# A softmax-weighted 3x3 filter on one Trainium2 core: coefficients stored as full rows once a half image, and a scan that squeezes two groups of four rows before it gathers two

## The chip, the cores and the metric

The kernel is written for one Trainium2 chip and runs on one of its cores. The metric is the device time of one execution in microseconds (us), the median of several runs. Engines are called as in the profile: PE (TensorE matmul), PEld (its weight load), DVE (VectorE), ACT (ScalarE), POOL (GpSimd), SP (SyncE, which here only issues DMAs).

## The reference

The input x is 4 images of 256 channels by 256 x 256 pixels, float32. For each pixel nine weights are computed from x, and the nine neighbours are summed with them:

```python
compressed = jnp.einsum('bchw,oc->bohw', x, w_comp)            # 256 -> 64 channels
logits = lax.conv_general_dilated(compressed, w_gen, window_strides=(1, 1), padding='SAME', ...) + b_gen   # 64 -> 9, 3x3
kw = jax.nn.softmax(logits, axis=1)
kw = kw.reshape(B, H, W, K, K) * _hamming2d()
kw = kw / (kw.sum(axis=(-1, -2), keepdims=True) + 1e-08)
kw = jnp.transpose(kw, (0, 3, 4, 1, 2)).reshape(B, KK, H, W)
xp = jnp.pad(x, ((0, 0), (0, 0), (pad, pad), (pad, pad)), mode='reflect')
for i in range(K):
    for j in range(K):
        agg = agg + xp[:, :, i:i + H, j:j + W] * kw[:, i * K + j][:, None]
return x + (x - agg)
```

## The kernel before, in words

Each image goes through two stages, and all engines go through the same list of stages: scan 0, scan 1, scan 2, blend 0, scan 3, blend 1, blend 2, blend 3.

**The scan** makes the nine softmax weights of an image. It has 8 units of 32 rows. A unit is 8 groups of four rows (the code says quad, and `QUADS` is 8). For each quad PE *squeezes* (line 411: 256 channels to 64, odd and even rows side by side in two halves of the array's columns, into bank `squeeze_ps[k % 2]`), ACT copies the result into `squeezed` (line 573), and PE *gathers* it (line 425: products with the 3x3 taps, summed in PSUM). PE squeezes quad k and then gathers quad k-1. Once a unit PE shifts sums sideways (line 443), DVE adds bias, takes the maximum and subtracts it (lines 651 to 678), ACT takes the exponential (line 549, placed in ACT's order after the copy of a unit's last quad and ahead of the copies of the next unit), DVE divides (lines 681 to 690), PE flips the result (line 454) and ACT copies it out and stores it to `planes` in DRAM (lines 557 to 565). The shift of a unit stands in the next unit after the squeeze of quad 5, the flip one unit further after the squeeze of quad 2. The scan's units are a hardware loop (line 483) except for the first two.

**The refining** is POOL's alone. It turns a chunk of `planes` (half the rows, half the columns of an image; four chunks an image) into filter coefficients split in three bf16 parts (`pieces`), 30 steps a chunk, each waited for, and stores them to `coefs` in DRAM (line 934, eight DMAs a chunk). Its slowest part is the reciprocal, a power in eight pieces (line 875). Chunks 0 to 5 (images 0 and 1) are refined at once during scans 1 and 2, two more chunks at once in scan 3. The other eight are dealt out in the blends: the generator `chunk` yields between steps, and POOL takes three yields for each strip.

**The blend** filters an image in 32 strips of 8 rows, each in 7 groups of columns (six of 42 columns, a last of 4). SP and ACT load a strip of x (line 316), SP loads its coefficient rows into `kw_strip` (line 338, four buffers, asked for three strips ahead). For a group PE *spreads* the coefficients (line 500, two groups ahead), DVE masks them into a band (lines 754 and 758) and transposes x (line 767), PE multiplies (line 515) into one of four banks, and ACT copies the bank into `out_rows` (line 618). POOL adds the two rows that neighbouring strips share (line 944) and stores (line 308), in this order for a strip: carry of the left half, two refining yields, store of the lower half, carry of the right half, store of the upper half, one refining yield. There are three `out_rows` buffers. A buffer is strip number within the image modulo 3, so at the border between two images strip 0 takes the buffer of strip 30, two strips back. ACT waits for that buffer's store to land before it copies into it.

Strips 0 to 3 and 28 to 31 of a blend are written out. The 24 between are a loop of 12 that runs twice on PE, ACT, DVE and SP:

```python
with eng.Fori(0, (STRIPS - 2 * SLOTS) // LOOP_STRIPS) as m:      # line 279
    for j in range(SLOTS, SLOTS + LOOP_STRIPS):
        strip(m, j)
```

## Time and profile before

| what | value |
|---|---|
| median of 3 runs | 2344.3 us (2341.08 to 2345.82) |
| the profiled execution | 2339.57 us, its span 2337.8 us |
| PE busy | 2172.8 us, 93% |
| DVE, ACT, POOL busy | 1479.3, 986.2, 1414.4 us |
| moved by DMA | 859.26 MB, 368 GB/s over the span |
| granted TensorE clock, mean | 0.97 |

The span is the time from the first to the last instruction of the profiled execution; its own device time is 1.8 us more. The profiled execution is 4.7 us under the median of the runs. Busy shares are means over stages that have different limits, so the stages are read apart below.

### The profile page before, as it was taken

The page shows a single profiled execution, that of the slowest core. Times are in us where ns is not written, and L with a number is a line of the kernel's source. Part 1 is how long each engine was busy: PE and PEld are TensorE (multiplying, and loading weights), DVE is VectorE, ACT ScalarE, POOL GpSimd, SP SyncE. Part 2 cuts the span into 40 slices and gives each one's busy share as a digit, 9 for nine tenths or more (in the row PEclk, how much of TensorE's full clock was granted, in tenths as well). Part 3 has the DMA queues.
Part 4 walks back from the last instruction along what each step waited for, and adds up shares of the span by engine and source line. Part 5 has one row for each costly group of instructions (what it writes and reads, how often), then busy time and mean ns, then how long its engine had stood idle before and what let it go on. Part 6 is the DMA issues. An engine that isn't in the chain of part 4 may idle for free. (4 is left out here: it accounts for less than half of the span.)

```text
span 2337.8 us, 47211 instructions
## 1 busy us (share of the span) xinstructions
PE 2172.8 (93%) x15040; PEld 1740.4 (74%) x15040; DVE 1479.3 (63%) x2651; ACT 986.2 (42%) x2145; POOL 1414.4 (61%) x1368
## 2 busy tenths in 40 slices
PE   8999999999899899999989889888889998998998
PEld 3555555555598899945569889788788897998997
DVE  1333434444687788723467777676767786887886
ACT  1222222222255555612235445445445564565565
POOL 1000499969879873439608994871989994343333
PEclk9999999999899999999999989999999999999999
DMA  9999999999899999999989999999999999999998
GB/s 388 353 343 352 363 362 364 375 344 367 271 362 377 394 358 412 415 423 376 354 269 361 373 399 321 316 371 354 353 358 409 383 397 382 376 412 403 375 412 324
DMA packets 273419, 859.26 MB, mean 368 GB/s; under 512 B 25520, under 2 KB 35360, under 8 KB 240448
## 3 DMA queue, kind: packets, MB, share of 16 engines
q1 hardware_dynamic: 114112, 420.88, 48.5%
q0 software_dynamic: 78720, 292.09, 32.1%
q10 hardware_dynamic: 80384, 143.68, 18.0%
q8 instruction: 116, 1.90, 0.3%
q14 instruction: 87, 0.71, 0.1%
HBM read 564.49 MB, written 292.03 MB: 366 GB/s over the span
## 5 line engine op out<-in xcount | busy, mean ns | idle before, releaser
L515 PE MATMUL bank<-band,shared 128*128 128x140 f32 x9728 | 1327.7, 288 | 101.5 <-ACT out_rows L618 94.3
L515 PEld LDWEIGHTS bank<-band,shared 128*128 128x128 f32 x9728 | 1300.4, 195 | 137.5 <-ACT out_rows L618 78.8
L618 ACT COPY out_rows<-bank 128x420 f32<-128x420 f32 (+1 forms) x1792 | 790.6, 468 | 710.8 <-PE bank L515 442.7
L767 DVE STREAM_TRANSPOSE shared<-x_rows 128x768 f32<-128x768 f32 (+1 forms) x896 | 794.6, 887 | 0.2 <-issue 0.2
L754 DVE TENSOR_TENSOR band<-bank,const_sb 128x420 f32<-128x420 f32 x768 | 439.2, 572 | 318.7 <-PE bank L500 293.6
L411 PE MATMUL bank<-x_rows,comp_sb 128*64 128x512 f32 x2048 | 497.9, 607 | 13.3 <-DMA x_rows<-x 12.9
L308 POOL DMA_DIRECT2D out<-out_rows x256 | 191.3, 747 | 368.5 <-ACT out_rows L618 314.3
L944 POOL TENSOR_TENSOR out_rows<-out_rows 128x504 f32<-128x504 f32 x248 | 318.5, 1284 | 148.8 <-ACT out_rows L618 141.8
L573 ACT COPY shared<-bank 128x512 f32<-128x512 f32 x256 | 149.7, 585 | 595.2 <-PE bank L411 580.1
L875 POOL TENSOR_TENSOR norm<-norm,const_sb 128x16 f32<-128x16 f32 (+3 forms) x128 | 372.9, 2913 | 7.0
L425 PEld LDWEIGHTS bank<-gen_sb,shared 128*128 128x128 f32 x2048 | 250.2, 191 | 163.3 <-issue 144.4
L500 PE MATMUL bank<-kw_strip,spread_sb 128*128 128x420 bf16 (+1 forms) x896 | 299.4, 335 | 32.9 <-issue 15.2
L425 PE MATMUL bank<-gen_sb,shared 128*128 128x108 f32 x2048 | 285.8, 283 | 0.0
L411 PEld LDWEIGHTS bank<-x_rows,comp_sb 128*64 128x64 f32 x2048 | 125.3, 136 | 188.7 <-issue 158.8
L702 DVE TENSOR_TENSOR shared<-bank,shared 128x27 f32<-128x27 f32 x120 | 16.6, 180 | 318.4 <-PE bank L425 318.4
L818 POOL DMA_DIRECT2D raw<-planes x16 | 9.7, 608 | 249.5 <-DMA planes<-map_rows 247.1
L849 POOL TENSOR_TENSOR weighed<-raw,const_sb 128x135 f32<-128x135 f32 (+1 forms) x144 | 68.6, 491 | 116.3 <-DMA raw<-planes 101.1
L500 PEld LDWEIGHTS bank<-kw_strip,spread_sb 128*128 128x128 bf16 x896 | 99.1, 111 | 37.7 <-issue 19.9
L934 POOL DMA_DIRECT2D coefs<-pieces x128 | 91.6, 722 | 6.7 <-POOL pieces L925 5.4
L651 DVE TENSOR_TENSOR logits<-bank,shared 128x288 f32<-128x288 f32 x64 | 26.3, 453 | 109.5 <-PE bank L443 109.5
L714 DVE COPY shared<-bank 128x405 f32<-128x405 f32 (+1 forms) x128 | 72.9, 570 | 30.4 <-PE bank L425 30.3
L681 DVE TENSOR_REDUCE total<-logits 128x64 f32<-128x576 f32 x32 | 24.1, 753 | 39.9 <-ACT logits L549 39.9
(47 smaller groups left out, 790.9 us busy)
## 6 DMA issues: line engine op xcount, KB each, us to landing
x_rows<-x SPq DMA_DIRECT2D x256, 1024.0 KB, 7.9
out<-out_rows POOLq DMA_DIRECT2D x248, 1024.0 KB, 13.7
x_rows<-x SPq DMA_DIRECT2D x256, 512.0 KB, 13.5
x_rows<-x ACTq DMA_DIRECT2D x256, 512.0 KB, 11.2
kw_strip<-coefs SPq DMA_DIRECT2D x120, 80.0 KB
planes<-map_rows ACTq DMA_DIRECT2D x96, 96.0 KB, 6.6
kw_strip<-coefs SPq DMA_DIRECT2D x120, 55.0 KB
out<-out_rows POOLq DMA_DIRECT2D x4, 1280.0 KB, 13.9
```

What stands on the lines that cost most here:

```text
L308: queue.dma_start(dst, out_rows[j % OUT_BUFS][:, :, lo:hi, :].rearrange("p c y w -> p c (y w)"))\
L411: last = nc.tensor.matmul(squeeze_ps[half][odd * COMP:(odd + 1) * COMP, :], comp_sb[:, c, :], tiles[q][:, c, row:row + 3:2, :], start=c == ...
L425: last = nc.tensor.matmul(gather_ps[par][wh][:, yy * JK:yy * JK + PAIR_TAPS], squeezed[k % 2][:, pair, wh, :], gen_sb[:], start=yy == 0, s ...
L500: last = nc.tensor.matmul(dst, spread_sb[:, j * SR % K, :], src, start=True, stop=True, skip_group_check=True)
L515: last = nc.tensor.matmul(o[:, :, b * ZC:b * ZC + cols], turned[r][:, b, c * P:(c + 1) * P], band[r][:, b, :, 0:cols], start=True, stop=Tr ...
L573: nc.scalar.copy(squeezed[k % 2][:], squeeze_ps[k % 2][:].rearrange("p (y w eo) -> p y eo w", y=2, eo=WH))\
L618: nc.scalar.copy(out_rows[buf][:, c, :, t * GROUP_COLS:t * GROUP_COLS + cols], blend_ps[(2 * (j * GROUPS + t) + c) % OUT_BANKS][:, 0:OR * ...
L754: nc.vector.tensor_tensor(band[r][:].rearrange("p b y z -> p b (y z)"), o.rearrange("p b y z -> p b (y z)"), mask.unsqueeze(1).to_broadcas ...
L767: nc.vector.transpose(turned[(j * GROUPS + t) % RING][:, 0:n].rearrange("p b c -> p (b c)"), bass.AP(x_rows[j % SLOTS], PAD + t * GROUP_CO ...
L875: last = nc.gpsimd.tensor_tensor(n1[:, part], n0[:, part], number("-1", part.stop - a), ALU.pow)
L934: nc.gpsimd.dma_start(dst[:, to * KK:(to + end - i) * KK], mine[:, i * KK:end * KK])\
L944: nc.gpsimd.tensor_tensor(mine, mine, out_rows[(s - 1) % OUT_BUFS][:, :, SR:OR, cols], ALU.add).then_inc(carried, 1)
```

## The change

The order of the stages and the arithmetic stay. These things change:

- In the scan PE squeezes quads k and k+1 and then gathers quads k-2 and k-1. `squeezed` has four buffers for two, the two PSUM banks stay, and each squeeze now waits for the copy of the quad two back. The flip stands after the squeeze of quads 2 and 3, the shift after the squeeze of quads 6 and 7.
- The blend has no loop: all 32 strips are written out on every engine, and buffers and waits count strips and groups through the whole program. So `out_rows` goes on in turn from one image to the next.
- In a blend that follows a blend PE spreads the first two groups of the next image ahead of the last multiplications of this one.
- `kw_strip` has three buffers for four; the rows of strip s+3 are asked for once the spreads of strip s are done (before: those of strip s-1).
- `pieces` is as wide as the image. A chunk of left columns stores nothing and ends five yields earlier; the chunk of right columns behind it stores both as rows of 256 columns. So 64 DMAs for 128, in the same eight shapes. Three intermediate results of the reciprocal move from `norm` into rows of `coef` that are free then.

The core of the diff:

```diff
+SQUEEZED = 4
-KW_BUFS = 4
-KW_AHEAD = KW_BUFS - 1
-LOOP_STRIPS = SLOTS * OUT_BUFS
+SPREADS_AHEAD = 2
+KW_BUFS = 3
...
-    pieces = sb("pieces", [P, PARTS * KK, CHUNK], bf16)
-    norm = sb("norm", [P, 4, CHUNK])
+    pieces = sb("pieces", [P, PARTS * KK, W], bf16)
+    norm = sb("norm", [P, CHUNK])
...
+            if img or not isinstance(it, int) or it > 0 or k >= 2:
+                pe.wait_ge(squeeze_copied, img * IMAGE_QUADS + it * QUADS + k - 1)
...
-            for k in range(QUADS):
+            for k in range(0, QUADS, 2):
                 squeeze(img, it, k)
+                squeeze(img, it, k + 1)
                 if flips and k == 2:
                     flip(*flips)
-                if shifts and k == 5:
+                if shifts and k == 6:
                     shift(*shifts)
                 if k:
+                    gather(img, it, k - 2)
                     gather(img, it, k - 1)
...
-            every_strip(pe, strip)
+            first, end = step_of(img * STRIPS), step_of((img + 1) * STRIPS)
+            if before[0] != "blend":
+                for g in range(first, first + SPREADS_AHEAD):
+                    spread(g)
+            for g in range(first, end):
+                if g + SPREADS_AHEAD < end or after[0] == "blend":
+                    spread(g + SPREADS_AHEAD)
+                multiply(g)
...
+                if strip + KW_BUFS in ahead:
+                    sp.wait_ge(spreaded, step_of(strip + 1))
+                    load_kw(strip + KW_BUFS)
...
-            if n:
-                pool.wait_ge(coefs_stored, 16 * coef_stores(n))
+            if wc == 0 and n:
+                pool.wait_ge(coefs_stored, 16 * coef_stores(img, ht - 1))
...
+            if wc < len(CHUNK_COLS) - 1:
+                return
             for rows in COEF_ROWS:
...
-                        nc.gpsimd.dma_start(dst[:, to * KK:(to + end - i) * KK], mine[:, i * KK:end * KK])\
+                        nc.gpsimd.dma_start(dst[:, to * KK:(to + end - i) * KK], pieces[rows, i * KK:end * KK])\
```

PE, the second half of a scan unit before: squeeze (L411) and gather (L425) in turn, the shift (L443) between the squeeze of quad 5 and the gather of quad 4, then the loop's branch (L483).

```order
L440 ISA
L443 MATMUL bank<-shared,const_sb 128x288 x2
L419 REGISTER_ALU
L425 MATMUL bank<-gen_sb,shared 128x108 x4
L411 MATMUL bank<-x_rows,comp_sb 64x512 x4
L419 REGISTER_ALU
L425 MATMUL bank<-gen_sb,shared 128x108 x4
L411 MATMUL bank<-x_rows,comp_sb 64x512 x4
L419 REGISTER_ALU
L425 MATMUL bank<-gen_sb,shared 128x108 x4
L483 REGISTER_ALU
L483 COMPARE_AND_BRANCH
```

The same place now; squeeze is L380, gather L394, shift L412, the branch L455.

```order
L376 REGISTER_ALU
L380 MATMUL bank<-x_rows,comp_sb 64x512 x4
L376 REGISTER_ALU
L380 MATMUL bank<-x_rows,comp_sb 64x512 x4
L409 ISA
L412 MATMUL bank<-shared,const_sb 128x288 x2
L390 REGISTER_ALU
L394 MATMUL bank<-gen_sb,shared 128x108 x8
L455 REGISTER_ALU
L455 COMPARE_AND_BRANCH
```

The shift has moved behind the unit's last squeeze, with only two gathers between it and the unit's end, and squeezes and gathers stand in pairs.

PE at the end of the blend's loop before: spread (L500), multiply (L515), and the branch (L279) back to strip 4 of the written text.

```order
L500 MATMUL bank<-kw_strip,spread_sb 128x420
L509 REGISTER_ALU
L511 ISA
L515 MATMUL bank<-band,shared 128x10x4
L511 REGISTER_ALU
L515 MATMUL bank<-band,shared 128x10x4
L279 REGISTER_ALU
L279 COMPARE_AND_BRANCH
L500 MATMUL bank<-kw_strip,spread_sb 128x420
```

PE at the start of blend 0 now (spread is L474, multiply L488); it goes on like this through all strips.

```order
L412 MATMUL bank<-shared,const_sb 128x288 x2
L474 MATMUL bank<-kw_strip,spread_sb 128x420 x3
L488 MATMUL bank<-band,shared 128x10x14 x6
L474 MATMUL bank<-kw_strip,spread_sb 128x420
L488 MATMUL bank<-band,shared 128x10x14 x6
```

No branch and no register arithmetic is left in the blends.

## Rows read from the trace of the kernel before

**Rows 1.** Page, part 1: busy time, share of span, instructions by engine.

```profile
PE 2172.8 (93%) x15040; PEld 1740.4 (74%) x15040; DVE 1479.3 (63%) x2651; ACT 986.2 (42%) x2145; POOL 1414.4 (61%) x1368
```

**Rows 2.** Stage table: PE, PEld, DVE, ACT, POOL; then PEclk, DMA share, GB/s.

```profile
409.00:610.00 201.00, 201.00 (x1104) 103.56 (x1104) 86.18 (x213) 48.66 (x88) 177.40 (x168) 1.00 0.99 360
1595.00:1981.00 386.00, 344.16 (x2663) 334.43 (x2662) 287.21 (x448) 197.24 (x449) 294.08 (x291) 0.95 1.03 374
1981.00:2326.00 345.00, 330.38 (x2649) 323.20 (x2648) 285.61 (x448) 198.85 (x447) 126.80 (x126) 0.99 1.00 390
```

**Rows 3.** Timeline of PE, end of the third scan: start, length, work, idle before.

```profile
...
609.29 1.14 PE L425 MATMUL bank<-gen_sb,shared 128*128 128x108 f32 x8
610.36 1.94 PE L411 MATMUL bank<-x_rows,comp_sb 128*64 128x512 f32 x8
612.23 2.04 PE L425 MATMUL bank<-gen_sb,shared 128*128 128x108 f32 x16
617.21 0.86 PE L454 MATMUL bank<-const_sb,probs 128*96 128x128 f32 x6 [2.95 <-DVE probs L690]
...
```

**Rows 4.** Timeline of PE's weight loads inside one squeeze.

```profile
...
104.82 0.14 PEld L411 LDWEIGHTS bank<-x_rows,comp_sb 128*64 128x64 f32 x2 [0.28 <-issue]
105.25 0.14 PEld L411 LDWEIGHTS bank<-x_rows,comp_sb 128*64 128x64 f32 x2 [0.29 <-issue]
...
```

**Rows 5.** Timelines of PE, DVE, ACT: the softmax chain of one unit.

```profile
...
102.23 1.31 PE L443 MATMUL bank<-shared,const_sb 128*128 128x288 f32 x4
...
108.22 0.76 DVE L678 TENSOR_TENSOR logits<-logits,top 128x576 f32<-128x576 f32 x1
...
109.75 0.69 ACT L549 ACTIVATE logits<-logits 128x576 f32<-128x576 f32 x1
...
111.84 0.83 DVE L690 TENSOR_TENSOR probs<-logits,scale 128x288 f32<-128x288 f32 x2
...
```

**Rows 6.** Waits of the whole run; then the longest such wait in ACT's timeline.

```profile
ACT logits L549 <- DVE logits L678: 15.2, 7, 3.9
...
314.98 0.68 ACT L549 ACTIVATE logits<-logits 128x576 f32<-128x576 f32 x1 [3.90 <-DVE logits L678]
...
```

**Rows 7.** Timeline of PE where the blend's loop is run a second time.

```profile
...
811.94 1.59 PE L515 MATMUL bank<-band,shared 128*128 128x140 f32 x12
...
819.34 0.53 PE L500 MATMUL bank<-kw_strip,spread_sb 128*128 128x420 bf16 x1 [5.25 <-DVE band L754]
...
2161.53 0.53 PE L500 MATMUL bank<-kw_strip,spread_sb 128*128 128x420 bf16 x1 [6.17 <-issue]
...
```

**Rows 8.** Timeline of PE: the narrow last group, once a strip.

```profile
...
1497.07 0.18 PE L500 MATMUL bank<-kw_strip,spread_sb 128*128 128x40 bf16 x1
...
1507.26 0.18 PE L500 MATMUL bank<-kw_strip,spread_sb 128*128 128x40 bf16 x1
...
```

**Rows 9.** Timelines of ACT and PE at two borders between blends.

```profile
...
1606.22 1.75 ACT L618 COPY out_rows<-bank 128x420 f32<-128x420 f32 x4 [10.00 <-DMA out<-out_rows]
...
1606.88 3.14 PE L515 MATMUL bank<-band,shared 128*128 128x140 f32 x12 [5.74 <-ACT out_rows L618]
...
1989.20 2.19 ACT L618 COPY out_rows<-bank 128x420 f32<-128x420 f32 x5 [7.42 <-DMA out<-out_rows]
...
```

**Rows 10.** Groups by line: count | busy us, mean ns | idle before, releaser.

```profile
L875 POOL TENSOR_TENSOR norm<-norm,const_sb 128x16 f32<-128x16 f32 (+3 forms) x128 | 372.9, 2913 | 7.0
L944 POOL TENSOR_TENSOR out_rows<-out_rows 128x504 f32<-128x504 f32 x248 | 318.5, 1284 | 148.8 <-ACT out_rows L618 141.8
...
L573 ACT COPY shared<-bank 128x512 f32<-128x512 f32 x256 | 149.7, 585 | 595.2 <-PE bank L411 580.1 <-PE bank L425 15.0
...
L934 POOL DMA_DIRECT2D coefs<-pieces x128 | 91.6, 722 | 6.7 <-POOL pieces L925 5.4 <-issue 1.3
```

**Rows 11.** Loads of coefficient rows: who waited for them (us, times).

```profile
...
  PE bank L500: 4.3, 5
...
```

**Rows 12.** Timeline of POOL at its first store of output.

```profile
...
641.01 1.49 POOL L308 DMA_DIRECT2D out<-out_rows  x2 [6.15 <-ACT out_rows L618]
```

More of the change, by code:

```diff
@@ L64 @@
 STRIPS = H // SR
+STEPS = STRIPS * GROUPS
 KW_PITCH = W
@@ L268, in schedule @@
             else:
-                blend(img, after, before[1] if before[0] == "scan" else None)
+                blend(img, before, after)
     def blends_before_scan(img):
         return sum(stage == "blend" for stage, _ in order[:order.index(("scan", img))])
-    def every_strip(eng, strip):
-        for j in range(SLOTS):
-            strip(0, j)
-        with eng.Fori(0, (STRIPS - 2 * SLOTS) // LOOP_STRIPS) as m:
-            for j in range(SLOTS, SLOTS + LOOP_STRIPS):
-                strip(m, j)
-        m, j0 = divmod(STRIPS - SLOTS, LOOP_STRIPS)
-        for j in range(j0, j0 + SLOTS):
-            strip(m, j)
@@ L355, in scan @@
             if after[0] == "blend":
-                for j in range(KW_AHEAD):
-                    first_kw(after[1], j)
+                for j in range(KW_BUFS):
+                    load_kw(after[1] * STRIPS + j)
             for q in range(SLOTS):
@@ L514, in multiply, with blend @@
                 for b, cols in enumerate(blocks_of(t)):
                     last = nc.tensor.matmul(
-                        o[:, :, b * ZC:b * ZC + cols], turned[r][:, b, c * P:(c + 1) * P],
-                        band[r][:, b, :, 0:cols], start=True, stop=True, skip_group_check=True)
+                        o[:, :, b * ZC:b * ZC + cols], turned[g % RING][:, b, c * P:(c + 1) * P],
+                        band[g % RING][:, b, :, 0:cols], start=True, stop=True, skip_group_check=True)
                 last.then_inc(blended, 1)
-        def blend(img, after, finish):
-            if finish is not None:
-                shift(finish, UNITS - 1)
+        def blend(img, before, after):
+            if before[0] == "scan":
+                shift(before[1], UNITS - 1)
@@ L525, in blend @@
             pe.wait_ge(spread_ready, 1)
-            for t in range(2):
-                spread(img, 0, 0, t)
-            def strip(m, j):
-                for t in range(GROUPS):
-                    if t + 2 < GROUPS:
-                        spread(img, m, j, t + 2)
-                    elif not is_last(m, j):
-                        spread(img, m, j + 1, t + 2 - GROUPS)
-                    multiply(img, m, j, t)
-                    if finish is not None and in_first(m) and (j, t) == (1, 2):
-                        flip(finish, UNITS - 1)
-            every_strip(pe, strip)
+            first, end = step_of(img * STRIPS), step_of((img + 1) * STRIPS)
[6 more added lines that the diff above has]
+                multiply(g)
+                if before[0] == "scan" and g == first + GROUPS + 2:
+                    flip(before[1], UNITS - 1)
         pe.wait_ge(weights_in, 32)
@@ new lines, in collect, with blend @@
+                    .then_inc(collected, 1)
+        def blend(img, before, after):
+            ahead = strips_of(img, after)
+            for j in range(STRIPS):
+                strip = img * STRIPS + j
+                for t in range(GROUPS):
+                    collect(strip, t)
+                    if before[0] == "scan" and (j, t) == (0, 3):
+                        exponent(before[1], UNITS - 1)
+                    if before[0] == "scan" and (j, t) == (1, 4):
+                        map_out(before[1], UNITS - 1)
+                if strip + SLOTS in ahead:
+                    act.wait_ge(turned_up, step_of(strip + 1))
+                    load_quarters(act, strip + SLOTS, range(QUARTERS // 2, QUARTERS))
@@ L946, in blend @@
         def blend(img, steps):
-            pool.wait_ge(collected, COLLECTS_BEFORE + 2 * group(img, 1))
-            for part in range(STORE_PARTS):
-                store_rows(nc.gpsimd, img, 0, 0, part)
-            for s in range(1, STRIPS):
-                carry_rows(img, s, 0)
-                next(steps, None)
-                next(steps, None)
-                pool.wait_ge(collected, COLLECTS_BEFORE + 2 * group(img, s + 1))
-                store_rows(nc.gpsimd, img, *divmod(s, LOOP_STRIPS), 1)
-                carry_rows(img, s, 1)
-                pool.wait_ge(carried, CARRIES_BEFORE + img * CARRIES + 2 * s)
-                store_rows(nc.gpsimd, img, *divmod(s, LOOP_STRIPS), 0)
+            for strip in range(img * STRIPS, (img + 1) * STRIPS):
+                first = strip % STRIPS == 0
+                if not first:
+                    carry_rows(strip, 0)
+                    next(steps, None)
+                    next(steps, None)
+                pool.wait_ge(collected, CH * step_of(strip + 1))
+                store_rows(nc.gpsimd, strip, 1)
+                if not first:
+                    carry_rows(strip, 1)
+                    pool.wait_ge(carried, carries(strip, 1))
+                store_rows(nc.gpsimd, strip, 0)
```

293 lines of the change are left out of this document (125 added, 168 removed).

## The prediction

> **What bounds the kernel now.** I read the page first, then the table by stages, then the timelines of single places, since the busy shares are means over two kinds of stage. PE is busy 93% of the span [rows 1], and the stage table says why that is not the whole answer [rows 2]. In a scan under refining PE is busy in all of 201 us at full clock, at a DMA share of 0.99: the scan is PE's. In a blend it is not: blend 3, where POOL refines nothing, takes 345 us, blend 2, with three chunks, 386 us, both with PE idle in part and a DMA share of 1.00 to 1.03. What a blend could take is read from an undisturbed strip: the narrow last group comes every 10.19 us [rows 8], so 32 strips are 326 us. Blend 3 loses 19 us against that, blend 2 60 us. The reader should see three kinds of loss there: PE waits for the branch of the loop [rows 7], PE waits for ACT, which waits for a store to land [rows 9], and POOL's own work, where three pieces of the power (2.9 us each), two carries (1.3 each) and two issues of stores (0.7, if they cost as much as those of line 934) come to about 13 us a strip, more than 10.19 [rows 10].
>
> **The scan's order.** From one squeeze to its gather is 1.87 us, from that gather to the next squeeze 1.07 [rows 3], so a quad is 2.94 us and two are 5.88. The pieces of a doubled group are in the trace. Inside a squeeze weight loads follow at 0.43 us [rows 4], four to a squeeze, so a second squeeze right behind the first adds 1.72. The 16 gathers in a row at the scan's end take 2.04 us where eight take 1.14 [rows 3], so a second gather adds 0.90. A pair of quads is then 1.87 + 1.72 + 1.07 + 0.90 = 5.56 us: 0.32 less, the price of two changes between the two kinds of work. 128 pairs in four scans give 41 us. The new wait of a squeeze for the copy two quads back costs nothing: the copy takes 0.6 us [rows 10], and behind it lie a second squeeze and two gathers. DMA has to bring the same bytes 5% faster at a share that is 0.99 already; blend 2 runs at 1.03 [rows 2], so it can, just.
>
> **What the later shift costs.** Before, the shift came after quad 5 of 8. Now it comes 2.9 us ahead of the unit's end (about 1.1 of its 1.31 us [rows 5], the rest overlaps, and two gathers). Behind it DVE needs until 108.98, 6.75 us after the shift's start, to subtract the maximum, and until 112.67, 10.44 us, to finish the weights [rows 5]. The exponential stands in ACT's order ahead of the copies of the next unit. Squeeze 2 of that unit starts 2.9 + 5.56 = 8.5 us after the shift and needs copy 0, which is 0.7 (exponential) and 0.6 (copy) behind the subtraction. So the subtraction may be done at 7.2 us. An undisturbed unit keeps that with 0.45 us to spare; the flip, at 12.0, has 1.6. Before, there were about 4 us to spare, and a late chain cost PE nothing. Late chains are in the trace: ACT waited for the subtraction 7 times, 15.2 us in all, 3.90 at the worst, counted from 7.5 us, all of them under refining or at a scan's end [rows 6]. What was hidden by that spare time now stops PE: 15.2 plus 0.3 for each is 17 us, and for the three waits near 4 us another 3 us at half clock. At the end of scans 2 and 3 the flip already waited 2.95 us [rows 3] behind two squeezes and gathers that stood between shift and flip; now only gathers stand there, 4 us less, twice: 8 us. The scans gain 41 - 17 - 3 - 8 = 13 us.
>
> The Trainium skill ("SBUF — State Buffer", section "SBUF: two separate sides") has a rule that speaks against this part of the change: a VectorE instruction with two SBUF inputs and a GpSimd instruction exclude each other for their whole length. The subtraction has two such inputs. If each of the four such steps of a chain met one power piece, a chain would be late in every unit under refining, which the trace does not bear out (7 late of 32); this is the slower rival below.
>
> **The loop of the blend.** At the second pass PE stood 5.25 us in blend 0 and 6.17 in blend 3, the first and last of four such stops, with "issue" or a DVE held in the same way as the releaser [rows 7]. After a stop of this length 12 multiplications take 3.14 us for 1.59 [rows 7, 9]: half clock, 1.2 for 2.4 GHz, and 1.6 us lost. So 7 us each, 28 in all. In blend 3 I take the whole 7. In the three others POOL and the stores catch up during such a stop, and what they would have been late for comes back elsewhere; I take half of 21, so 18 in all. The written-out code is longer, but strips 0 to 3 are written out already and run at the same pace.
>
> **The borders.** At the two borders ACT waited 10.00 and 7.42 us for a store to land, PE 5.74 in the first [rows 9]. Some of this is the buffer of strip 30 being taken again two strips later. With a distance of three, 10.2 us more pass before it is needed. Between nothing and 13 us (5.74 and its 1.6 of clock, and as much less at the second border as ACT's wait is shorter), I take 9, since stores were late here for other reasons too. Spreading ahead adds under 1 us.
>
> **Three coefficient buffers.** The rows of strip s+3 are asked for about 8 us later, still two strips (20 us) ahead. In the whole run PE waited 4.3 us for such loads [rows 11]. I take nothing; if the cover fails, at most a few times that.
>
> **Stores of coefficients.** 64 issues fewer at 0.72 us are 46 us of POOL [rows 10]. In the scans POOL is off the path: it waited 6.15 us for the first output [rows 12], and refining ends 17 us of issues earlier while blend 0 starts some 10 us earlier. In the blends four chunks lose five light yields each. These lay in strips where POOL had time anyway, and they gave it time to recover between the last heavy steps and the next chunk's power. So bounds of 10 us to either side; I take 0. Longer rows make the same bytes cheaper for DMA, which counts where its share is above 1. "DMA: Bandwidth & Descriptors" of the Trainium skill (section "Specifications") puts the line at 512 bytes, below which a write is read, changed and written back; rows of 252 and 260 bytes become 512, and this trace's rows give no price for it.
>
> **The sum.** -13 -18 -9 +0 = -40 us. The profiled execution, 2339.6, would become 2299.6; carried to the median of the runs, 2344.3 - 40 = 2304 us. The scan's part is safe in its mechanism and open in what it gives back; the blend's part the other way round.
>
> **The rivals.**
> - *Everything is kept* (0.15). The chain is late in few units, and nothing comes back in blends 0 to 2: -41 + 5 + 8 - 28 - 13 - 10 for cheaper stores = -79, so 2265 us. For it: the stops of PE in the loop are real idle time. Against it: blends 0 to 2 are limited by POOL and stores too.
> - *The scan gains nothing* (0.15). The 0.32 us belongs to the wait and register instructions and not to the change of kind, or it is eaten by the chain in full: the blend's -27 alone, 2317 us. Against it: the squeeze of an odd quad waits for no semaphore and starts as late.
> - *The blend gains nothing* (0.10). DMA at a share of 1.03 sets the blend, and idle time removed in one place returns in another: -13, 2331 us. For it: the DMA share stays above 1 in blend 2 although PE is idle 42 us there.
> - *Slower* (0.09). One mechanism: DVE's chain, now with 0.45 us to spare, is late in each of the some 18 units under refining. At the worst wait seen, 3.9 + 0.3 us, and 1.6 of clock, 18 units lose 104 us for the 20 taken above: 2304 + 84 = 2388 us. It decides from 60 / 18 = 3.3 us per unit.
>
> The forecast has the remaining 0.51, with a range of its own of 2285 to 2323.
>
> **How the numbers follow.** A measurement of this kernel cannot tell less than about 0.2%, 5 us, from no change. Faster: the forecast, the first two rivals and most of the third, 0.88. Slower 0.09, the same 0.03. The range of 2262 to 2335 holds the forecast and the three faster rivals up to their centres, and leaves out the slower one and the far side of the first.
>
> **What would show it.** In the profile after: pairs of quads every 5.56 us in scan 0, which should take about 11 us less than now; ACT's wait for the subtraction of the order of the 15 us and more, and for the first time PE waiting for ACT's copies in scans 1 to 3; no stop of PE at strip 16; strip 0 of blends 2 and 3 near 10.2 us; blend 3 near 331 us. The prediction is wrong if scan 0 keeps its 2.94 us a quad, if PE waits in undisturbed units, or if blends 0 to 2 stay at their old lengths with more waits for stores.

## The result, and the profile of the changed kernel

| kernel | median, us | runs | lowest to highest |
|---|---|---|---|
| before | 2344.55 | 20 | 2333.85 to 2350.05 |
| changed | 2330.48 | 20 | 2316.51 to 2353.03 |

The ratio is 0.9943, 95% interval [0.9928, 0.9957]: the change makes the kernel 14 us faster, where 40 were forecast. The time lies inside the wide range of 2262 to 2335, near its slow end, and outside the forecast's own of 2285 to 2323. One of the 20 runs of the changed kernel, 2353.03 us, lies over 1.5% above the fastest, counts as slow and is not in the ratio. The profiled execution of the changed kernel took 2316.51 us, the fastest of its 20 runs, and that of before 2339.57: read side by side, the two traces show 23 us and not the 14 of the medians. So the sizes of the terms are taken from medians of experiments below, and the traces are read for the places.

Part 1 of the page of the changed kernel: busy time, share of the span, instructions by engine.

```profile
PE 2128.8 (92%) x15040; PEld 1738.2 (75%) x15040; DVE 1470.2 (64%) x2647; ACT 993.8 (43%) x2145; POOL 1367.8 (59%) x1303
```

Against [rows 1], PE has lost 44 us of busy time and POOL 47. That is what the change was costed to remove on each (41 and 46). The time fell by a third of either.

The stage table of the changed kernel, in the order scan 0, 1, 2, 3, then blend 0, 1, 2, 3. Columns as in [rows 2]: stretch, its length, PE, PEld, DVE, ACT and POOL busy, granted clock, DMA share, GB/s.

```profile
9.80:200.90 191.10, 188.23 (x1074) 100.99 (x1074) 60.48 (x187) 46.93 (x83) 0.00 (x0) 1.00 0.98 386
200.90:401.00 200.10, 192.52 (x1107) 104.65 (x1106) 82.72 (x212) 48.30 (x88) 144.73 (x127) 0.99 0.95 365
401.00:614.70 213.70, 199.77 (x1132) 109.47 (x1132) 96.02 (x234) 49.97 (x91) 180.74 (x168) 0.97 0.97 356
980.50:1190.50 210.00, 192.34 (x1099) 105.14 (x1100) 73.77 (x201) 47.23 (x85) 110.75 (x101) 0.98 1.00 375
614.70:980.50 365.80, 339.28 (x2664) 330.05 (x2663) 291.99 (x459) 200.91 (x451) 229.09 (x221) 0.96 1.00 370
1190.50:1575.20 384.70, 344.09 (x2647) 332.80 (x2646) 292.79 (x459) 197.38 (x446) 277.25 (x260) 0.95 0.99 354
1575.20:1957.40 382.20, 340.74 (x2658) 331.69 (x2657) 287.17 (x448) 197.81 (x449) 288.55 (x283) 0.95 1.03 379
1957.40:2302.50 345.10, 330.18 (x2661) 321.86 (x2661) 285.24 (x448) 203.60 (x450) 126.84 (x126) 1.00 1.01 393
```

And of the kernel before, for scan 0, blend 1 and blend 3, cut in the same way:

```profile
9.40:210.80 201.40, 200.22 (x1080) 101.67 (x1080) 64.74 (x200) 47.31 (x84) 0.42 (x9) 1.00 0.93 364
1198.00:1595.70 397.70, 348.01 (x2664) 334.89 (x2663) 293.92 (x459) 195.97 (x449) 288.62 (x276) 0.94 0.99 350
1981.20:2325.90 344.70, 330.08 (x2645) 322.90 (x2645) 285.61 (x448) 198.63 (x447) 126.80 (x126) 0.99 1.00 390
```

Scan 0, where POOL refines nothing, gave 10.3 us. The other three scans together lost 6: cut in the same way they took 617.6 us before and take 623.8 now. Blend 1 gave 13 us, blends 0 and 2 between 3 and 4 each; blend 3, where 14 were expected, gave nothing.

**An undisturbed unit.** PE in scan 0 of the changed kernel (start, length, work):

```profile
29.06 3.65 PE L380 MATMUL bank<-x_rows,comp_sb 128*64 128x512 f32 x16
32.64 2.04 PE L394 MATMUL bank<-gen_sb,shared 128*128 128x108 f32 x16
34.61 3.65 PE L380 MATMUL bank<-x_rows,comp_sb 128*64 128x512 f32 x16
```

A pair of quads takes 34.61 - 29.06 = 5.55 us; 5.56 were put together from the pieces in [rows 3, 4].

**A unit with a late chain.** PE, ACT, DVE and POOL in scan 1 (in brackets the idle time before, and what ended it):

```profile
344.25 1.31 PE L412 MATMUL bank<-shared,const_sb 128*128 128x288 f32 x4
...
357.15 5.35 PE L380 MATMUL bank<-x_rows,comp_sb 128*64 128x512 f32 x16 [4.27 <-ACT shared L542]
...
374.13 1.31 PE L412 MATMUL bank<-shared,const_sb 128*128 128x288 f32 x4
```

```profile
355.94 0.68 ACT L518 ACTIVATE logits<-logits 128x576 f32<-128x576 f32 x1 [10.98 <-DVE logits L638]
356.53 1.05 ACT L542 COPY shared<-bank 128x512 f32<-128x512 f32 x2
```

```profile
346.46 4.05 DVE L618 TENSOR_TENSOR logits<-logits,shared 128x288 f32<-128x288 f32 x2
...
353.94 1.96 DVE L638 TENSOR_TENSOR logits<-logits,top 128x576 f32<-128x576 f32 x1
```

```profile
347.79 2.41 POOL L876 TENSOR_TENSOR weighed<-coef,pieces 128x1170 f32<-128x1170 f32 x1
350.28 2.23 POOL L878 TENSOR_TENSOR pieces<-weighed,const_sb 128x1170 bf16<-128x1170 f32 x1
352.59 2.70 POOL L880 TENSOR_TENSOR coef<-weighed,pieces 128x1170 f32<-128x1170 f32 x1
```

DVE and POOL in the next unit, where POOL is in the pieces of the power (line 832):

```profile
376.33 0.83 DVE L618 TENSOR_TENSOR logits<-logits,shared 128x288 f32<-128x288 f32 x2
...
380.12 0.76 DVE L638 TENSOR_TENSOR logits<-logits,top 128x576 f32<-128x576 f32 x1
```

```profile
375.65 6.40 POOL L832 TENSOR_TENSOR coef<-norm,const_sb 128x16 f32<-128x16 f32 x2
```

The reader should see one chain in the late unit, from POOL up to PE. DVE's two additions (line 618) take 4.05 us and the subtraction 1.96; in the next unit, beside the power, they take 0.83 us and 0.76. In the late unit the additions end at 350.51, just after POOL's 2.41 us instruction, and the subtraction ends at 355.90, just after the 2.70 us one (355.29). ACT has been standing at the exponential since 344.96 with the copies of the next unit behind it, and PE stands 4.27 us for the first of these. The stop also brings the clock down: the 16 matmuls of the next two squeezes take 5.35 us for 3.65, at a mean granted clock of 0.67. From one shift to the next it is 29.88 us instead of 23.84.

Who waited for whom in the whole run (us in total, times, longest):

```profile
ACT out_rows L582 <- DMA out<-out_rows: 186.6, 39, 11.6
PE bank L488 <- ACT out_rows L582: 98.6, 28, 9.0
PE bank L380 <- ACT shared L542: 15.9, 7, 4.3
PE bank L423 <- DVE probs L650: 12.8, 2, 7.9
```

The third line is new: PE waits for copies of the scan 7 times. Nine units take more than 23.84 us, by 22.8 us in sum; 1.2 of it falls in a unit whose chain is on time, where PE waits for x, so 21.6 are left for late chains. The fourth line is the flip at the end of scans 2 and 3: 12.8 us where it was 2.95 [rows 3] and 1.98. The second was 94.3 in 34 waits before, the first 162.5 in 32: the changed kernel waits more for stores of output, not less.

**Blend 3.** The two stops of PE that the forecast took out are gone. One strip across the border into blend 3 (the narrow group) of the changed kernel, then of the kernel before:

```profile
1955.91 0.18 PE L474 MATMUL bank<-kw_strip,spread_sb 128*128 128x40 bf16 x1
...
1966.10 0.18 PE L474 MATMUL bank<-kw_strip,spread_sb 128*128 128x40 bf16 x1
```

```profile
1977.91 0.18 PE L500 MATMUL bank<-kw_strip,spread_sb 128*128 128x40 bf16 x1
1994.64 0.18 PE L500 MATMUL bank<-kw_strip,spread_sb 128*128 128x40 bf16 x1
```

That is 10.19 us for 16.73. There is also no stop at strip 16. What stands in their place is a wait for coefficient rows in most strips from strip 8 on, 0.8 us in the mean (its sum in blend 3, then one of them in PE's timeline):

```profile
PE bank L474 <- DMA kw_strip<-coefs: 13.8, 18, 1.3
```

```profile
2129.00 0.37 PE L474 MATMUL bank<-kw_strip,spread_sb 128*128 128x420 bf16 x1 [1.03 <-DMA kw_strip<-coefs]
```

In the kernel before, PE waited for these loads 4.3 us in the whole run [rows 11].

### The profile page after: what moved, and what is told of

The parts are those of the page before. It is cut to its first block and busy times, and to the rows that moved or that the text cites. A ratio compares the mean times of both kernels' runs of the same rounds, so it can differ in the third digit from the quotient of the medians.

```text
span 2314.7 us, 41725 instructions
## 1 busy us (share of the span) xinstructions
PE 2128.8 (92%) x15040; PEld 1738.2 (75%) x15040; DVE 1470.2 (64%) x2647; ACT 993.8 (43%) x2145; POOL 1367.8 (59%) x1303
## 5 line engine op out<-in xcount | busy, mean ns | idle before, releaser
L488 PE MATMUL bank<-band,shared 128*128 128x140 f32 x9728 | 1319.7, 287 | 104.7 <-ACT out_rows L582 98.6
L488 PEld LDWEIGHTS bank<-band,shared 128*128 128x128 f32 x9728 | 1294.1, 194 | 136.7 <-issue 96.4
L582 ACT COPY out_rows<-bank 128x420 f32<-128x420 f32 (+1 forms) x1792 | 798.8, 467 | 682.8 <-PE bank L488 456.3
L380 PE MATMUL bank<-x_rows,comp_sb 128*64 128x512 f32 x2048 | 474.2, 606 | 37.4 <-DMA x_rows<-x 21.0
L832 POOL TENSOR_TENSOR coef<-norm,const_sb 128x16 f32<-128x16 f32 (+3 forms) x128 | 373.0, 2914 | 6.9
L380 PEld LDWEIGHTS bank<-x_rows,comp_sb 128*64 128x64 f32 x2048 | 138.2, 138 | 276.3 <-issue 238.2
L474 PE MATMUL bank<-kw_strip,spread_sb 128*128 128x420 bf16 (+1 forms) x896 | 299.1, 334 | 18.3 <-DMA kw_strip<-coefs 13.8
L394 PEld LDWEIGHTS bank<-gen_sb,shared 128*128 128x128 f32 x2048 | 240.6, 192 | 59.5 <-issue 52.7
L394 PE MATMUL bank<-gen_sb,shared 128*128 128x108 f32 x2048 | 254.0, 277 | 0.0
L474 PEld LDWEIGHTS bank<-kw_strip,spread_sb 128*128 128x128 bf16 x896 | 99.3, 111 | 25.1 <-DMA kw_strip<-coefs 19.2
L518 ACT ACTIVATE logits<-logits 128x576 f32<-128x576 f32 x32 | 21.9, 683 | 206.3 <-DVE logits L638 206.3
L423 PEld LDWEIGHTS bank<-const_sb,probs 128*96 128x96 f32 x192 | 20.5, 130 | 36.1 <-issue 22.9
## 6 DMA issues: line engine op xcount, KB each, us to landing
out<-out_rows POOLq DMA_DIRECT2D x248, 1024.0 KB, 12.8
```

What stands on the lines that cost most here:

```text
L380: last = nc.tensor.matmul(squeeze_ps[half][odd * COMP:(odd + 1) * COMP, :], comp_sb[:, c, :], tiles[q][:, c, row:row + 3:2, :], start=c == ...
L394: last = nc.tensor.matmul(gather_ps[par][wh][:, yy * JK:yy * JK + PAIR_TAPS], squeezed[k % SQUEEZED][:, pair, wh, :], gen_sb[:], start=yy ...
L474: nc.tensor.matmul(dst, spread_sb[:, strip % STRIPS * SR % K, :], src, start=True, stop=True, skip_group_check=True).then_inc(spreaded, 1)
L488: last = nc.tensor.matmul(o[:, :, b * ZC:b * ZC + cols], turned[g % RING][:, b, c * P:(c + 1) * P], band[g % RING][:, b, :, 0:cols], start ...
L582: nc.scalar.copy(out_rows[buf][:, c, :, t * GROUP_COLS:t * GROUP_COLS + cols], blend_ps[n % OUT_BANKS][:, 0:OR * GROUP_COLS].rearrange("p ...
L832: last = nc.gpsimd.tensor_tensor(n1[:, part], n0[:, part], number("-1", part.stop - a), ALU.pow)
```

## The experiments

The theories at the outset: *the parts are worth what the prediction says, but the coefficient stores cost*, against *idle time removed in one place comes back elsewhere because DMA is full*. Each ratio is to runs of the kernel before made beside it; "changed" is the changed kernel.

### Parts done alone or undone

**The loop alone.** The kernel before, with the 24 strips of the loop written out and nothing else:

```diff
-        with eng.Fori(0, (STRIPS - 2 * SLOTS) // LOOP_STRIPS) as m:
+        for m in map(Middle, range((STRIPS - 2 * SLOTS) // LOOP_STRIPS)):
```

> The kernel before with the blend's loop written out and nothing else changed: same scan, four coefficient buffers, three out_rows buffers with the old numbering, stores of coefficients a chunk. Theory D (DMA sets the blend; the stop at the branch was time in which DMA caught up, and comes back as waits): the stops of 5 to 7 us at strip 16 are gone, blend 3 stays within 3 us of its 343 us, the median falls by 6 us or less (ratio 0.997 to 1.000). Theory K (the stops are a gain, and the whole change lost it again by its third coefficient buffer): blend 3 falls by 7 us to about 336 us, the median by 15 us or more (ratio 0.994 or below).

Measured: 2329.5 us, ratio 0.9929 [0.9911, 0.9946], 17 us. Its blend 3 (stage row, then the wait for coefficient rows):

```profile
1968.70:2316.30 347.60, 330.72 (x2644) 322.56 (x2644) 285.26 (x448) 201.96 (x447) 126.82 (x126) 0.99 1.00 387
```

```profile
PE bank L503 <- DMA kw_strip<-coefs: 11.6, 14, 1.3
```

The term's size is right (18 forecast), its place is not: blend 3 takes 347.6 us for 344.7 although its stop is gone, and the gain lies in blends 0 to 2, 11 us in the traces, mostly in blend 1 (390.4 for 397.7).

**The scan's order undone** in the changed kernel:

```diff
-            for k in range(0, QUADS, 2):
+            for k in range(QUADS):
                 squeeze(img, it, k)
-                squeeze(img, it, k + 1)
...
-                if shifts and k == 6:
+                if shifts and k == 5:
```

> The changed kernel with the scan's old order (one squeeze, one gather, two buffers), all else as changed: the blend's parts alone. By the profile after, the scans gained about 4 us and the blends 20 in that one execution, the fastest of 20. Theory D: the blends' parts are worth about 10 us or less in the median (ratio 0.996 or above) and the scans' order the rest of the 14. Theory K: the same figure, since the third coefficient buffer is in it; blend 3 keeps its waits of about 1 us a strip for coefficient rows. If instead the scan's order is worth nothing or less in the median (its 42 us eaten by late chains), this kernel is as fast as the changed one or faster (ratio 0.994 or below).

Measured: 2332.43 us, ratio 0.9941 [0.9920, 0.9962], against 0.9943 for the changed kernel. The new order as it stands is worth nothing that can be told.

**The changed kernel again**, on another chip:

> The changed kernel as it is, run and profiled again beside the next three. Its 20 runs went from 2317 to 2353 us while the four kernels tried so far stayed within 5 to 13 us, and its profiled execution was the fastest of all. If the spread is in how DVE's chain meets POOL's steps, a slower execution shows it in the units of scans 1 to 3 (more units over 23.84 us) with blends as before; if it is in the blends, the scans take about 815 us together as in the first profile and blends 0 to 2 more than 1133 us. Either way the median should come out near 2330 us (ratio 0.993 to 0.995).

Measured: 2330.99 us, ratio 0.9948 [0.9925, 0.9971].

**Coefficients stored a chunk at a time as before**, first with four buffers of coefficient rows, then with three (without the last edit):

```diff
-            if wc < len(CHUNK_COLS) - 1:
-                return
...
-                        nc.gpsimd.dma_start(dst[:, to * KK:(to + end - i) * KK], pieces[rows, i * KK:end * KK])\
+                        nc.gpsimd.dma_start(dst[:, to * KK:(to + end - i) * KK], pieces[rows, i * KK:end * KK, 0:cols])\
...
-KW_BUFS = 3
+KW_BUFS = 4
```

> The changed kernel with four coefficient buffers again (rows of strip s+4 asked for after the spreads of strip s) and, to have the room, stores of coefficients a chunk as before (128 DMAs). Theory K: the waits of about 1 us a strip in blend 3 go, blend 3 falls from 343 us to about 330, and the median falls 10 us or more below the changed kernel's (ratio 0.990 or below). Theory D: blend 3 waits as long for x, for stores or for coefficient rows, stays within 3 us of 343 us, and the ratio stays at 0.993 or above.

> The changed kernel with three coefficient buffers but stores of coefficients a chunk as before (128 DMAs). It parts the 16 us between the changed kernel and the one with both undone. Theory B (the third buffer costs): as slow as the changed kernel, 2325 us or more (ratio 0.992 or above). Theory F (full rows in one burst cost, by delaying stores of output on the same queue or by moving POOL's steps against DVE's chain): as fast as with four buffers, 2318 us or less (ratio 0.989 or below).

Measured: 2314.7 us, ratio 0.9871 [0.9851, 0.9891], and 2311.18 us, ratio 0.9871 [0.9849, 0.9892]. So the fourth buffer is worth nothing, and storing full rows costs (0.9943 - 0.9871) x 2344.55 = 17 us.

**Both the scan's order and the stores undone**, with four buffers. What is left of the change is the written-out blend, the buffers that go on in turn, and the spreads ahead:

> The kernel before with only the written-out blend, the out_rows buffers counted through the program and the first two spreads of the next image ahead: old scan, four coefficient buffers, stores a chunk. Against the kernel before with the loop written out alone (2329.5 us, ratio 0.9929) it gives the worth of the borders. As predicted: 9 us less, 2320 us (ratio 0.989). If the stores are late there for want of DMA in any case: within 4 us of it (ratio 0.991 to 0.993).

Measured: 2322.98 us, ratio 0.9908 [0.9890, 0.9927]. Against the loop alone (0.9929) the borders are worth 5 us, with intervals that overlap; with the stores undone the scan's order is worth 0.9908 - 0.9871, that is 9 us.

### The late chain

**The exponential later.** In the changed kernel the exponential moves in ACT's order behind the copy of quad 1 of the next unit, the flip and the copying out of its result by two quads:

```diff
-                if flips and k == 2:
+                if flips and k == 4:
...
-                if maps and k == 3:
+                if exps and k == 1:
+                    exponent(*exps)
+                if maps and k == 5:
                     map_out(*maps)
-            if exps:
-                exponent(*exps)
```

> The changed kernel with the exponential placed in ACT's order after the copy of quad 1 of the next unit (not ahead of quad 0), the flip after quads 4 and 5 and the copies to planes after quad 5. The subtraction may then be 13 us behind the shift and not 7.2. Theory L (late chains, DVE held by POOL, eat half of the scan's gain): every unit takes 23.84 us, no PE wait for the copy in scans 1 to 3, scans 1 to 3 together some 22 us shorter than in the changed kernel, the median 15 to 23 us below the changed kernel's (ratio to the kernel before 0.985 to 0.988). Rival (DMA would have held the scans anyway): PE waits for x tiles instead and the ratio stays at 0.992 or above.

Measured: 2307.16 us, ratio 0.9847 [0.9827, 0.9868], 23 us under the changed kernel. A unit of scan 1 with a late chain, PE and ACT:

```profile
294.07 1.31 PE L412 MATMUL bank<-shared,const_sb 128*128 128x288 f32 x4
...
317.90 1.31 PE L412 MATMUL bank<-shared,const_sb 128*128 128x288 f32 x4
```

```profile
306.35 0.68 ACT L518 ACTIVATE logits<-logits 128x576 f32<-128x576 f32 x1 [4.98 <-DVE logits L638]
```

The exponential starts 12.3 us after the shift, later than in the unit shown above (11.7), and PE still comes to the next shift in 23.83 us. PE's wait for copies of the scan falls to 0.8 us. This is the loss that the prediction put at 20 us, and it can be had back. In the traces all of it lies in the scans, 789.2 us together for 814.9, while blends 0 to 2 take 1147.3 for 1132.7; the traced execution of the changed kernel is its fastest.

**The same with chunk-wise stores and four buffers:**

> All three: the exponential placed later, stores a chunk, four buffers. If the late chains and the third buffer with full rows are independent costs, the two gains of 23 and 16 us add to about 2291 us (ratio 0.977). If both are the same thing (the slow runs of the changed kernel are late chains), or if blend 3 and the ends of the others are held by DMA, it is near the kernel with the later exponential alone, 2303 to 2308 us (ratio 0.983 to 0.985).

Measured: 2302.69 us, ratio 0.9834 [0.9802, 0.9866]. Beside the later exponential alone (0.9847) the old stores add 3 us, where they gave 17 by themselves: these two do not add.

### The missing yields

**Five empty yields put back** into the chunk of left columns; the stores stay full rows:

```diff
             if wc < len(CHUNK_COLS) - 1:
+                for _ in COEF_ROWS:
+                    yield
                 return
```

> The changed kernel with five empty yields at the end of each chunk of left columns, so that POOL's refining steps lie in the same strips as before; the stores of full rows as changed. The stores of full rows cost 18 us against stores a chunk (ratio 0.995 against 0.987). Theory P (the five light yields gave POOL time to recover between heavy steps; without them it is late for more stores): back to 2311 to 2318 us (ratio 0.986 to 0.989). Theory Q (the burst of twice the bytes on the queue that also stores the output is what costs): stays at 2326 us or more (ratio 0.992 or above).

> The changed kernel with five empty light yields in the chunk of left columns, run again because its six runs lay in two groups, near 2294 and near 2314 us. If the missing yields are the cause, the median is again 20 to 30 us under the changed kernel's 2330, whichever group a run falls in; if the six runs were luck, it comes near 2325.

Measured: 2305.7 us, ratio 0.9817 [0.9778, 0.9856], and on another chip 2300.15 us, ratio 0.9860 [0.9829, 0.9892]. The edit adds only empty steps to POOL's order and saves 30 and 19 us by the ratios. Blends 0, 1 and 2 of the second:

```profile
612.90:975.00 362.10, 336.99 (x2663) 327.50 (x2661) 292.37 (x459) 200.02 (x451) 229.25 (x221) 0.97 0.99 376
1186.00:1557.30 371.30, 337.72 (x2647) 327.13 (x2646) 292.73 (x459) 197.91 (x446) 277.40 (x260) 0.96 0.99 364
1557.30:1930.00 372.70, 341.97 (x2658) 330.87 (x2656) 288.15 (x448) 194.88 (x448) 289.02 (x283) 0.96 1.03 389
```

They are 3.7, 13.4 and 9.5 us shorter than in the changed kernel, the scans the same in sum. In the trace of the first run, 2314.58 us, blends 0 to 2 are 17 us shorter and the scans 17 us longer. What the yields do is seen on POOL in blend 0, where the first chunk ends (line 882) and the next begins (line 805). The changed kernel, then the one with the yields:

```profile
727.19 1.26 POOL L902 TENSOR_TENSOR out_rows<-out_rows 128x504 f32<-128x504 f32 x1
728.41 2.08 POOL L882 TENSOR_TENSOR pieces<-coef,const_sb 128x1134 bf16<-128x1134 f32 x1
730.57 0.49 POOL L805 TENSOR_TENSOR weighed<-raw,const_sb 128x135 f32<-128x135 f32 x1
```

```profile
727.72 2.09 POOL L882 TENSOR_TENSOR pieces<-coef,const_sb 128x1134 bf16<-128x1134 f32 x1
730.10 0.74 POOL L286 DMA_DIRECT2D out<-out_rows  x1 [0.30 <-POOL pieces L882]
730.87 1.30 POOL L904 TENSOR_TENSOR out_rows<-out_rows 128x520 f32<-128x520 f32 x1
732.47 0.74 POOL L286 DMA_DIRECT2D out<-out_rows  x1 [0.30 <-POOL out_rows L904]
733.23 1.28 POOL L904 TENSOR_TENSOR out_rows<-out_rows 128x504 f32<-128x504 f32 x1
734.45 0.74 POOL L286 DMA_DIRECT2D out<-out_rows  x1
```

With the yields POOL brings stores and carries of two strips one after the other, down to 737.6, and only then begins the next chunk. Without them it goes on with the next chunk at once, and PE stands at 752.34 for a store that is late:

```profile
752.34 3.14 PE L488 MATMUL bank<-band,shared 128*128 128x140 f32 x12 [4.38 <-ACT out_rows L582]
```

In the kernel with the yields PE has no such stop from 737 to 801. Over the whole trace PE waits 98.6 us for the copies into `out_rows` in the changed kernel, and 79.9 and 80.7 in the two traces with the yields.

**A yield after each of the eight stores** instead of after each row group, nothing for the left chunk:

```diff
                             .then_inc(coefs_stored, 16)
-                yield
+                        yield
```

> The changed kernel with a yield after each of the eight stores of full rows and not after each group of rows, so that the burst is spread over eight yields for five; the chunk of left columns without its five yields, as changed. Theory Q (burst): a part of the 18 us comes back, 2315 to 2323 us (ratio 0.988 to 0.991). Theory P (missing light yields): little, 2325 us or more (ratio 0.992 or above).

Measured: 2327.45 us, ratio 0.9937 [0.9909, 0.9965]. Spreading the burst of stores gives nothing that can be told, and neither do three more light yields behind the chunk of right columns. What the runs above put back with profit are the light yields behind the chunk of left columns.

### DMA out of the way

Both kernels with three quarters of the lower halves' stores left out, so that the output lacks three rows of eight; changed and before, one run each:

```diff
-        hi = SR // 2 if not part else SR + 1 if j == STRIPS - 1 else SR
+        hi = SR // 2 if not part else SR // 2 + 1
```

> The changed kernel with only one of the four rows of each strip's lower half stored: the output lacks three rows of eight, and DMA has about a fifth less to move in a blend. Theory D (blend 3 is held by DMA's rate): its waits of about 1 us a strip go, and blend 3 takes 326 to 329 us for 345. Rival (held by PE, POOL or the order of waits): it stays above 338 us. Blends 0 to 2 tell what is POOL's: what is left above 326 us there is not DMA's.

> The kernel before with the same rows left out. With DMA out of the way the stop at the loop's branch should be worth what the prediction took for it, and the buffer numbering at the borders too: blend 3 takes 326 us and 7 to 8 for the branch and up to 5 for its first strip, 333 to 339 us, where the changed kernel without these rows takes 326 to 329. If blend 3 is the same in both, the stop costs nothing even then.

Measured: 2246.55 and 2278.27 us. Blend 3 of the two, and the loop's stop in the second:

```profile
1907.00:2233.40 326.40, 326.40 (x2661) 321.94 (x2659) 285.24 (x448) 203.39 (x449) 126.53 (x126) 1.00 0.99 334
```

```profile
1931.00:2265.50 334.50, 328.50 (x2645) 322.54 (x2645) 285.58 (x448) 199.58 (x447) 126.47 (x126) 0.99 0.96 324
```

```profile
2101.35 0.53 PE L500 MATMUL bank<-kw_strip,spread_sb 128*128 128x420 bf16 x1 [4.74 <-issue]
```

Once there is less to move, blend 3 of the changed kernel runs at the undisturbed pace (326 us, as worked out from [rows 8]), and the stop costs the kernel before its 8 us. With all stores both take 345. So in blend 3 the stop is real, and it was hidden behind DMA. The DMA share does not tell this: it is 0.99 in the changed kernel with fewer stores too. The rate does, 334 GB/s there for 393 with all stores.

### The two mendings together

The later exponential and the five yields, in one kernel:

> The changed kernel with both mendings at once: the exponential, the flip and the copying out of the maps moved later as in the run with the later exponential, and five empty light yields put back into the chunk of left columns. Theory: the two losses lie in different stages (late chains in scans 1 to 3, missing light yields in blends 0 to 2), so the units come at 23.84 us and scans 0 to 3 take about 790 us, while the blends take some 1460 to 1475: about 2285 us, and faster than either mending alone (2307 and 2306). Rival: idle time taken out of one place comes back in another because DMA is at a share above 1 in the blends; then it stays at 2300 to 2306 us.

Measured: 2279.74 us (2276.04 to 2297.6, 6 runs), ratio 0.9765 [0.9731, 0.9798] against 2335.78 us of the kernel before in the same session. By the ratios that is 42 us under the changed kernel and 55 under the first. Alone the two give 23 and 19 to 30, and they add as far as the intervals tell. Only the scans' part is seen in the trace, whose execution was the slowest of the six, 2297.6 us: there the scans take 790.9 us for 814.9, but blends 0 to 2 take 1139.5 for 1132.7. Of the kernels run here this one has the lowest median.

## Why the prediction was wrong in size

By the ratios, the change comes apart like this (us; the ratios above times 2344.55, each row against the one before it):

| step | forecast | measured | kernel that shows it |
|---|---|---|---|
| loop written out | -18 | -16.6 | loop alone, 0.9929 |
| buffers in turn, spreads ahead | -9 | -4.9 | both undone, 0.9908 |
| the scan's order | -13 | -8.7 | chunk-wise stores, 0.9871 |
| third buffer for the fourth | 0 | 0 | three buffers, 0.9871 |
| full rows, five yields fewer | 0 | +16.9 | the changed kernel, 0.9943 |
| sum | -40 | -13.4 | |

Each measured ratio is known to some 0.002, 5 us.

**The step that failed is the last of the table.** The prediction said of the five light yields that "they gave it time to recover between the last heavy steps and the next chunk's power", and then took 0 between bounds of 10 us. The mechanism was named and not priced, and the bound was too small: 17 us net, and 19 to 30 for the yields alone. The working had what was needed. In a heavy strip POOL needs 13 us for a pace of 10.19 by the prediction's own sum [rows 8, 10], so by this estimate it falls behind by about 3 us a strip. Three `out_rows` buffers take up only so much of that. In the fence above the stores and carries of two strips, with nothing between, take 737.6 - 730.1 = 7.5 us of the 20.4 that two strips have, so they can clear 13 us of it. Taking those away puts one chunk's backlog on top of the next one's: that is how I read the 18 to 19 us by which PE's waits for copies into `out_rows` differ. The 46 us of issues saved (POOL is busy 47 us less) buy little, since POOL's sum was not the limit.

What the full rows give by themselves is seen at the same spacing of steps: with the yields back the ratio is 0.9817 or 0.9860 for 0.9871 with chunk-wise stores, so 3 to 13 us faster. "DMA: Bandwidth & Descriptors" of the Trainium skill (section "Specifications") says that a write below 512 bytes costs DMA a read as well. The runs agree in sign, with intervals that overlap, and can't tell it from the 64 issues saved on POOL.

**The scan** was right in its mechanism, and to the hundredth in its unit: 5.55 us a pair. Of its takings-back, the late chains cost 21.6 us in the trace where 17 and 3 were put, and the flips at the ends of scans 2 and 3 cost 7.9 us more than before where 8 were put. PE also waits 8.3 us for tiles of x in scan 3 where it waited 2.3, which was in no term. In the traces all four scans took 819.0 us and take 814.9. The forecast -13 stands against -9 with chunk-wise stores and nothing with full rows. Why the order gives less together with the full rows isn't settled.

"SBUF — State Buffer" of the Trainium skill (section "SBUF: two separate sides") says that a VectorE instruction with two SBUF inputs and a GpSimd instruction that reads SBUF exclude each other for the whole instruction. The late unit above agrees: additions of 0.83 us end just behind POOL's instruction of 2.41 us, a subtraction of 0.76 us just behind one of 2.70.

POOL's power does not agree, and there the measurement decides. It reads `norm` and a constant in SBUF, and the next unit above has the same additions and subtraction at full speed beside it. In the whole trace DVE has 192 such instructions in the softmax chains (lines 618, 632, 638, 650). Of these 48 overlap no POOL instruction but the power, and none is more than 0.04 us above the median of its line. Of the 64 that overlap another POOL instruction, 34 are more than 0.15 us above it, the worst 2.25. In the trace of before it is 0 of 46 and 37 of 73. So the prediction looked at the wrong instruction when it weighed its slower rival by a chain that meets power pieces: what lengthens their steps is POOL's other work, its long additions and multiplications above all. The rival put 18 units late by the worst wait; PE waited in seven.

**The loop** was right as a sum, 17 us by the medians for 18, and wrong in its parts. "In blend 3 I take the whole 7" failed: blend 3 gave 0, since DMA at 387 to 393 GB/s holds it at 345 us and more. In the traces, which are 9.6 us apart in all, blends 0 to 2 gave the 11 that were put there. A hint against the 7 stood in [rows 2]: blend 3 had the highest rate of the three stages, 390 GB/s.

"Runtime: NRT & Kernel Launch" of the Trainium skill (section "Instruction fetch mechanics") says that a taken branch outside the window fetched ahead makes the engine wait for its code. The stops agree (4.74 us here, 5.25 and 6.17 in [rows 7]), and with the loop alone written out none of them is left.

**The borders**: strip 0 of blend 3 comes at 10.19 us, as said; the sum is 5 us by medians for 9, within what the runs can tell. **The third buffer** is 0, as said.

The rival *the blend gains nothing* names 2331 us and the time is 2330, but its mechanism is not what happened: the blends gain from loop and borders, and give 17 us back in a step it does not have. It is right for blend 3 alone.

**How far each part is shown.** The late chains, the missing yields and blend 3's limit by DMA were each taken away alone and gave what was theirs, the last by one run of each kernel and with output left out. How the missing yields cost what they do, by late stores, is seen at one place and in PE's waits, and is in part argued. The 5 us of the borders is a difference of two medians with overlapping intervals. That the late exponential and chunk-wise stores do not add is measured and not explained.

## What to carry to other kernels

Before a light stretch is cut out of an engine that falls behind in heavy stretches, work out the backlog it clears, and put empty steps back if the order allows: here five empty yields a left chunk were worth 19 to 30 us, and 64 saved DMA issues with longer rows 3 to 13. When an operation is moved later in one engine's order, move what waits for it on the other engines as well, or its lateness reaches the engine that sets the pace. Before idle time of PE is counted as a gain, ask whether DMA could deliver faster: in blend 3 it could not, and the idle time came back as waits until bytes were taken away. A high DMA share alone does not say so. And when two engines may hold each other, look in the trace which instruction of the one lengthens which of the other.

## What the runs showed of the hardware that was not expected

- A short VectorE instruction with two SBUF inputs beside POOL's chain of long additions and multiplications can take several times its length: 4.05 us for two additions of 0.83 together, 1.96 for one subtraction of 0.76. Beside POOL's power pieces (2.9 us each) it keeps its length within 0.04 us, in 48 cases of 48.
- Two kernels with the same bytes in blend 3 take 345 us with a stop of 6 us in the middle or without one; without it, waits of 0.3 to 1.3 us for coefficient rows take its place.
- The changed kernel spreads over 28 us in the 19 runs of its ratio, the one before over 16 in 20. With the exponential later it is 7 us in 4 runs, with the yields too 22 us in 6. So the late chains are not all of the spread, and where the rest is from wasn't tested. In the two traces with the yields and the old place of the exponential the scans alone differ by 17 us.
